# The last three pairs of experts: where the rows come back and in what parts

## The edit

The seventh pair's rows (`i` = 6) come back in two parts: two tiles right behind its second `outer`, three in the middle of the last pair. The sixth pair's rows come back after two blocks of the seventh pair rather than four, and VectorE sums them ahead of the last `w1_low`. The last pair has no `OT`, no copy and no transposes: `outer_rows` forms its rows directly, with `HT` as the stationary operand and `w2` as the moving one, one tile after another, and each tile is combined and sent alone.

```diff
-        LAST_PARTS = ((NPAIR - 1, 0, HEAD), (NPAIR, HEAD, NS))
         LAST = NPAIR - 1
+        SPLIT = LAST - 1
+        def parts_before(i):
+            return i + max(0, i - SPLIT)
+        def parts(i):
+            part = parts_before(i)
+            if i < SPLIT:
+                return [(part, 0, NS)]
+            if i < LAST:
+                return [(part, 0, HEAD), (part + 1, HEAD, NS)]
+            return [(part + n, n, n + 1) for n in range(NS)]
+        ROWS = [bank01[:, 0:D], bank01[:, 512:512 + D], bank5[:, 0:D], bank67[:, 0:D],
+                bank67[:, 512:512 + D]]
...
         # GpSimd
-            for i in range(LAST):
-                send_tiles(i, i, 0, NS)
-            for part, n0, n1 in LAST_PARTS:
-                send_tiles(part, LAST, n0, n1)
+            for i in range(NPAIR):
+                for part, n0, n1 in parts(i):
+                    send_tiles(part, i, n0, n1)
...
         # VectorE
-                        yw[:, n, :], ps_y[:, n * D:(n + 1) * D],
+                        yw[:, n, :], ROWS[n] if i == LAST else ps_y[:, n * D:(n + 1) * D],
...
             def experts(i):
-                if 1 <= i < LAST:
+                if 1 <= i < SPLIT:
                     w1_low(i + 1)
                 if i >= 1:
-                    combine(i - 1, i - 1)
+                    for part, n0, n1 in parts(i - 1):
+                        combine(part, i - 1, n0, n1)
+                if i == SPLIT:
+                    w1_low(i + 1)
+                if i == LAST:
+                    for part, n0, n1 in parts(i):
+                        combine(part, i, n0, n1)
+                    return
                 for e in range(2):
                     dve.wait_ge(o_ps, 2 * i + e + 1)
...
-                    if i == LAST:
-                        part, n0, n1 = LAST_PARTS[e]
-                        combine(part, i, n0, n1)
...
         # TensorE
+                def outer_rows(e):
+                    if e == 0:
+                        pe.wait_ge(w2_in[i % RING], 16 * (i // RING + 1))
+                    for n in range(NS):
+                        lo, hi = max(n * P, e * CAP), min((n + 1) * P, (e + 1) * CAP)
+                        if lo >= hi:
+                            continue
+                        if n == 2:
+                            pe.wait_ge(o_done, 2 * LAST)
+                        if n == 3:
+                            pe.wait_ge(yw_done, parts_before(LAST))
+                        for f in range(NF):
+                            pe.wait_ge(h_done, 2 * NF * i + e * NF + f + 1)
+                            last = pe.matmul(ROWS[n][lo - n * P:hi - n * P, :],
+                                             HT[e][:, f, lo - e * CAP:hi - e * CAP],
+                                             w2[i % RING][:, e, f, :], start=(f == 0), stop=(f == NF - 1))
+                        if hi == (n + 1) * P:
+                            last.then_inc(y_ps, 1)
-                for c in range(NF):
-                    inner(c)
-                if i >= 1:
-                    rows_back(i - 1, 2 * i)
-                for c in range(NF, 2 * NF - 1):
-                    inner(c)
+                back = 2 if i == SPLIT else NF
+                for c in range(2 * NF - 1):
+                    if c == back and i >= 1:
+                        part, n0, n1 = parts(i - 1)[-1]
+                        rows_back(part, 2 * i, n0, n1)
+                    inner(c)
+                if i == LAST:
+                    outer_rows(0)
+                    inner(2 * NF - 1)
+                    outer_rows(1)
+                    return
                 outer(0)
-                if i < LAST:
-                    xt(i + 1)
+                xt(i + 1)
                 inner(2 * NF - 1)
-                if i == LAST:
-                    part, n0, n1 = LAST_PARTS[0]
-                    rows_back(part, 2 * NPAIR - 1, n0, n1)
                 outer(1)
-                if i == LAST:
-                    part, n0, n1 = LAST_PARTS[1]
-                    rows_back(part, 2 * NPAIR, n0, n1)
+                if i >= SPLIT:
+                    part, n0, n1 = parts(i)[0]
+                    rows_back(part, 2 * i + 1, n0, n1)
```

More of the change, by code:

```diff
@@ L922, in experts @@
                     if e == 0:
-                        after(dve, y_ps, i, 1)
+                        dve.wait_ge(y_ps, parts_before(i))
                     dve.tensor_copy(OT[:, e * CAP:(e + 1) * CAP], ps_o[e]).then_inc(o_done, 1)
@@ L1190, in outer @@
                     if e == 1:
-                        after(pe, yw_done, i, 1)
+                        pe.wait_ge(yw_done, parts_before(i))
                     for f in range(NF):
```

## The computation

```python
dispatch = jnp.einsum('sec,sd->ecd', sec_mask, tokens)      # 16 x 320 x 128
h = gelu(jnp.einsum('ecd,edf->ecf', dispatch, w1))          # 16 x 320 x 512
expert_out = jnp.einsum('ecf,efd->ecd', h, w2)              # 16 x 320 x 128
out = jnp.einsum('sec,ecd->sd', combine_weights, expert_out)
x = x + gb * out                                            # 8 x 512 x 128
```

## Where the time went without the edit

| | |
|---|---|
| time, median of 3 runs | 222.36 us (222.19 to 223.55) |
| time of the profiled execution | 221.95 us |
| span of the profiled execution | 220.2 us |
| mean granted TensorE clock | 0.949 |
| TensorE busy | 186.2 us (85%) |
| VectorE busy | 153.3 us (70%) |
| ScalarE busy | 150.9 us (69%) |
| GpSimd busy | 101.5 us (46%) |
| scattered stores of the output (line 439) | 40, 1054 ns of GpSimd each |

### Its profile

How to read it: one execution, slowest core, us unless ns; L and a number is a source line. 1 busy time by engine, 2 the same in 40 slices (tenths; PEclk the granted TensorE clock), 3 DMA queues, 4 the chain that set the end, 5 groups by cost and what they waited for, 6 DMA issues and landing times.

```text
span 220.2 us, 3901 instructions
## 1 busy us (share of the span) xinstructions
PE 186.2 (85%) x1128; PEld 149.4 (68%) x1128; DVE 153.3 (70%) x478; ACT 150.9 (69%) x438; POOL 101.5 (46%) x115
## 2 busy tenths in 40 slices
PE   7979989998998999698657779999999999999300
PEld 5858678687875988666445437788888887887100
DVE  3799799999999899999873244376684774836400
ACT  5398999999999999986562906558576485643000
POOL 6130132442046347656886520007466485474770
PEclk9999999999999999999995599999999999999855
DMA  5999999991104113412552229999977854110010
GB/s 143 290 347 358 360 351 327 335 263 58 48 3 151 47 48 127 158 53 79 183 194 83 78 77 304 358 355 323 322 228 218 287 160 149 33 42 12 24 37 0
DMA packets 37284, 38.60 MB, mean 175 GB/s; under 512 B 2591, under 2 KB 31334, under 8 KB 37264
## 3 DMA queue, kind: packets, MB, share of 16 engines
q1 hardware_dynamic: 33936, 31.29, 45.5%
q0 software_dynamic: 3328, 7.07, 9.0%
HBM read 19.19 MB, written 18.95 MB: 173 GB/s over the span
## 4 chain that ended last, share of the span: by engine, by line
PE 57%; DVE 16%; ACT 11%; issue 7%; POOL 4%; DMA 1%; POOLq 1%; DVEq 0%; ACTq 0%
PE bank L1194 16%; PE bank L1180 13%; PE bank L962 5%; ACT junk L476 3%; ACT ewkv L495 3%; PE bank L1063 2%; PE bank L1158 2%; PE bank L1014 2%; POOL dispatched_rows L417 2%; DVE w1l L882 2%; POOL out_dram L439 2%; PE bank L979 2%; PE bank L1151 2%; PE bank L1031 2%; PE bank L1000 2%
## 5 line engine op out<-in xcount | busy, mean ns | idle before, releaser
L439 POOL DMA_INDIRECT out_dram<-x_all,rest x40 | 42.2, 1054 | 43.4 <-DVE x_all L912 34.0
L417 POOL DMA_INDIRECT dispatched_rows<-rows,slot x32 | 31.5, 985 | 17.0 <-DVE slot L800 8.5
L1194 PE MATMUL bank<-HT,w 128*128 128x320 f32 x128 | 37.0, 432 | 0.0
L637 ACT ACTIVATE HT<-bank 128x320 f32<-128x320 f32 x64 | 28.0, 439 | 9.4 <-PE bank L1180 9.0
L1194 PEld LDWEIGHTS bank<-HT,w 128*128 128x128 f32 x128 | 23.5, 189 | 7.6
L1180 PE MATMUL bank<-xth,w1h 128*128 128x320 f32 x64 | 22.9, 358 | 0.3 <-DVE xtl L888 0.3
L924 DVE COPY OT<-bank 128x320 f32<-128x320 f32 x16 | 7.9, 492 | 21.9 <-PE bank L1194 21.9
L882 DVE TENSOR_TENSOR w1l<-w,w1h 128x1024 fp32r<-128x1024 f32 x8 | 16.2, 2028 | 6.9 <-DMA dispatched_rows<-rows,slot 6.9
L1180 PE MATMUL bank<-xth,w1l 128*128 128x320 f32 x64 | 19.8, 309 | 0.0
L1180 PE MATMUL bank<-xtl,w1h 128*128 128x320 f32 x64 | 19.8, 309 | 0.0
L476 ACT ACTIVATE junk<-bank 128x128 f32<-128x128 f32 x64 | 16.6, 291 | 2.6 <-PE bank L962 2.6
(11 more groups left out here) (161 smaller groups left out, 458.9 us busy)
## 6 DMA issues: line engine op xcount, KB each, us to landing
w<-in_L_ffn_w_dram SPq DMA_DIRECT2D x16, 512.0 KB, 8.3
dispatched_rows<-blank SPq DMA_DIRECT2D x8, 965.0 KB, 12.6
rest<-dispatched_rows SPq DMA_DIRECT2D x8, 645.0 KB, 6.4
hin<-dispatched_rows SPq DMA_DIRECT2D x7, 320.0 KB, 7.7
x_all<-in_L_attn_x_dram SPq DMA_DIRECT2D x8, 256.0 KB, 5.1
rows<-gb_row SPq DMA_DIRECT2D x8, 256.0 KB, 5.9
out_dram<-rows SPq DMA_DIRECT2D x8, 256.0 KB
out_dram<-x_all,rest POOLq DMA_INDIRECT x40, 3.0
```

The source lines that it names most:

```text
L417: pool.indirect_dma_start(out=disp_d, out_offset=bass.IndirectOffsetOnAxis(ap=slot[:, b, j:j + 1], axis=0), in_=rows[:, b, j, :], in_offse ...
L439: pool.indirect_dma_start(out=out_d.rearrange("b t d -> (b t) d"), out_offset=bass.IndirectOffsetOnAxis(ap=rest[i % RING][:, n, C_TOK - D: ...
L637: act.activation(HT[e][:, f, :], ps_h[c % HB][:, 0:CAP], ACT.Gelu_apprx_tanh).then_inc(h_done, 1)
L1194: last = pe.matmul(ps_o[e], w2[i % RING][:, e, f, :], HT[e][:, f, :], start=(f == 0), stop=(f == NF - 1))
```

## Measured

Run time went down by 1.4%.

| | before | after |
|---|---|---|
| time, median of 4 runs each on one chip | 222.96 us (222.19 to 224.40) | 220.80 us (219.88 to 225.67) |
| ratio of the times | | 0.9863, 95% interval 0.9815 to 0.9911 |
| time of the profiled execution | 221.95 us | 221.19 us |
| span of the profiled execution | 220.2 us | 219.4 us |

The kernel became about 1.4% faster, some 3 us by the ratio, 2.0 to 4.1 us by its interval. The forecast was 219.6 us, with a range of 218.7 to 221.1 us.

A forecast was written before the change was run, and what follows sets the result against it. GpSimd's unbroken run of ten stores plus a fixed tail was taken to set the end; starting the run at 198.6 to 199.0 us instead of 201.53 gains 2.5 to 2.9 us, giving 219.6 us, range 218.7 to 221.1.

The forecast's parts named there:

- What set the end: GpSimd's last ten scattered stores, unbroken at 1.276 us a tile, then a fixed tail; only an earlier start gains.
- Where the run starts: Seventh pair's first two tiles ready at about 197.8 us, so GpSimd begins at about 198.6 us; before, 201.53 us.
- the earlier sums of the sixth pair: On VectorE: summing the sixth pair earlier takes away the 199.0 us limit its issues set on the run's start.
- the sixth pair not moved at all: On GpSimd: sixth pair's last issue ends at 198.72 us, the next follows 0.3 us behind, so the start is 199.0 us.
- The run stays unbroken: TensorE's last rows, 48 instructions at 0.20 us from about 199.7 us, end near 209.8, in time for 210.1 us.
- feared 0.283 us: Strongest contrary case: each of TensorE's 48 takes 283 ns, last issue at 214.7 us, time 224.0 us; slower by over 1% 0.06.
- What the last pair's new form does: Last pair's rows in 48 TensorE instructions of 128 columns: required only to be in time, no gain counted.

## Afterwards

### Why the prediction was right, and where its steps were not

**What set the end: right.** The prediction said that GpSimd's unbroken run of ten scattered stores, the last two pairs' tiles at 1.276 us each, sets the end with a fixed tail behind it, so that only an earlier start of the run helps. In both traces the run lasts 11.5 us to its last issue and the tail 7.2 us. The main cause of the gain is the split of the seventh pair's rows: two tiles come back before the last pair starts, and the run of ten starts 2.45 us earlier, measured from the fifth pair's first issue, which the change leaves alone. With this split as the only edit, the time from that issue to the end fell from 36.45 to 34.49 us, with a time ratio of 0.9908 (0.9854 to 0.9962); with the split taken back out of the change it was 36.45 us, with a ratio of 0.9992 (0.9931 to 1.0052).

**Where the run starts: the step that failed.** The prediction let the seventh pair's own rows set the start, a gain of 2.9 us, because the earlier sums of the sixth pair would take away the limit of that pair's issues. Those issues stayed the limit, and the gain was 2.45 us, at the 2.5 us that the prediction gave for the sixth pair not moved at all. The sixth pair's first issue did come 0.9 us earlier. But VectorE's remainder of weights, 2.02 us, now ran beside the sixth pair's first issue and stretched it from 0.97 to 1.92 us. In the kernel before, the remainder also stretched an issue, by 0.66 us, but one behind which GpSimd was idle. With the sixth pair put back as it was, the time from the fifth pair's first issue to the end was the same within what the spans resolve (33.98 against 34.01 us). With the change kept and only the remainder left out, the issue took 0.97 us and the end came 0.59 us earlier. Then the run started 3.08 us earlier than in the kernel before, and the seventh pair's own rows did release it, as the prediction had it.

**The run stays unbroken: right, but by luck.** The prediction had TensorE's last rows done at 209.8 us and called that in time for a last issue at 210.1 us. It left out what stands between: in the trace after, the last products end at 207.84 us and their tile is ready at 208.55, 0.71 us later, and an idle GpSimd starts its issue another 0.82 us behind that. By these figures rows done at 209.8 us are sent at about 211.3 us, an estimate, and the run would have ended 1.2 us late. The run stayed whole because the products took less than the prediction allowed: it gave each of the last pair's 48 instructions of 128 columns 0.20 us, and feared 0.283 us, the mean length on the page. TensorE's timeline after (start, length, engine, line, operation, tiles, shapes, count):

```profile
201.24 2.96 PE L1232 MATMUL bank<-w,HT 128*128 128x128 f32 x24
...
204.77 3.07 PE L1232 MATMUL bank<-w,HT 128*64 128x128 f32 x24
```

and the larger group of that line in the same trace (count, busy us, mean ns, idle time):

```profile
L1232 PE MATMUL bank<-w,HT 128*128 128x128 f32 x32 | 4.0, 278 | 0.0
```

The 48 take 2.96 + 3.07 = 6.03 us, 0.126 us each, although the mean is still listed as 278 ns: the listed lengths overlap, and where one line runs alone its busy time over the count is what adds up. The 0.20 us came from 12.9 us over 64 in an attention loop of the kernel before (line 1014), and there two lines take turns, so that the busy time of each holds part of the other's. In the timeline before:

```profile
109.58 0.39 PE L1014 MATMUL bank<-diag_ga,hT 128*128 128x128 f32 x2
109.80 0.39 PE L1016 MATMUL bank<-woga,GT 128*128 128x128 f32 x2
```

two instructions are listed with 0.39 us, and the next two, of the other line, start 0.22 us behind them. The last tile, ready at 208.55 us, was issued at 212.25 us, with 2.9 us to spare.

**What the last pair's new form does: undersized.** The prediction counted no gain for it, only that its rows must not be late. With the last pair made by copy and transpose instead, and combined in two parts, its third tile missed its turn and the end came 0.53 us later. So, added in this order, the 2.44 us are 1.96 us from the split, 0.51 us from the last pair's new form (34.49 to 33.98 us), and nothing that shows from the earlier sums. The new form gains only beside the split: with the split alone taken out of the change, the end was where it was before. It has two parts, rows made directly and tiles combined one by one, and which of them does it was not tried. With the split as the only edit, VectorE began the products of the last three tiles at 208.50 us and had all three added at 209.97, too late for the third one's turn at 210.26 us (0.30 us behind the end of the issue before), since an idle GpSimd starts 0.82 us later. One product (0.35 us in the trace after) and one addition (0.29 us) would have had that tile ready at about 209.2 us, and so in time: by this estimate combining one tile at a time would do, without the direct rows.

### What to carry to other kernels

Where an in-order engine works off a queue to the end, find the first item of its last unbroken run, and ask what released that one item: that is what is worth moving, and what stands behind it must be just in time. When you move an instruction on one engine, look at what it will then run beside on the others: here the 0.9 us that an earlier sum won were lost to a longer store issue. When you check that a result comes in time, carry it to the start of the item that waits for it, with every engine in between. Where two executions differ upstream, compare distances from a mark that the change leaves alone, which here told apart 0.5 us that the intervals of the times could not.

### What the runs showed of the hardware

A VectorE subtraction of two SBUF inputs of 128 x 1024 elements held up GpSimd's issue of an indirect DMA. An issue that started while it ran lasted to 0.79 to 0.81 us behind its end, all 34 times in the seven traces: 1.63 us in the kernel before (from 188.86 to 190.49, subtraction to 189.69), 1.92 us after (to 195.31, subtraction to 194.51). The kernel without that subtraction had 0.97 us at that place. The Trainium skill, SBUF — State Buffer, section "Who interferes with whom", has a VectorE instruction with two SBUF inputs contend with a GpSimd instruction that reads SBUF, calls the shared ports an exclusive lock, and has issue order decide which of the two is held. The held issues fit that, though no run here shows the port itself. When the issue came first, neither was seen to wait: 31 times an issue began 0.02 to 0.10 us ahead of the subtraction (in the kernel before at 187.58, subtraction from 187.66), and it took 0.97 us and the subtraction 2.03 to 2.05 us, against 2.04 us for one with no issue near (from 143.09 us in the kernel before). The same section infers that a two-input operation takes only the shared read side and leaves the making of descriptors on GpSimd alone. Here the issue as a whole did suffer, by 0.95 us; it also reads the rows' offsets from SBUF, and which part of it was held was not tried.

An idle GpSimd started its store 0.81 to 0.82 us behind the end of the addition that released it. In a run of stores whose tiles were ready, the next started 0.30 us behind the last, whichever part of a pair it belonged to. Sending the last pair's tiles one by one cost GpSimd next to nothing: ten issues took 11.53 us to the last one's start with six waits among them, 11.48 us with two, and the 0.05 us are those of one issue that took 1.02 us in place of 0.97.
